# Reordering the head of a second expert stage, and splitting its last sums between two engines

### What is the reference?

```python
def ffn(x):                                     # on flat rows [2048, 128]
    probs = softmax(flat @ Wr + br)
    vals, idx = top_k(probs, 2)
    w = vals / (sum(vals) + EPS)
    for e in range(8):
        we = sum(w * (idx == e))
        hmid = gelu(flat @ W1[e] + b1[e])
        out_acc += we[:, None] * (hmid @ W2[e] + b2[e])
        weight_acc += we
    return out_acc / (weight_acc[:, None] + EPS)

x = x + 0.5 * ffn(layernorm(x))
x = x + attention(layernorm(x))                 # 16 heads, key width 16, value width 64
x = x + 0.5 * ffn(layernorm(x))
```

### What was edited?

Two constants move (logits, picks, rank and sends one tile later; the place stays at tile 6, where the rank now stands too), and the second half's transposes go from tile 1 to tile 2. VectorE loads the expert numbers of set 2 ahead of the residual addition, and adds the first biases of tiles 0 and 1 ahead of the second half's normalised rows. In the last sums of set 3, ScalarE multiplies the rows of the second picks by their gates, in place, and VectorE adds four of them in one operation.

```diff
--- before.py
+++ after.py
@@ -51,7 +51,8 @@
 
 SUMS, SUMS_PER = (TILES + 5, TILES + 9), 2
 NORMED = SUMS[0] + 2 * HT // SUMS_PER + 1
-LOGITS, PICKED, RANKED, PLACED, SENT = 2, 3, 5, 6, 4
+FORWARD = (0, 2)
+LOGITS, PICKED, RANKED, PLACED, SENT = 3, 4, 6, 6, 5
 
 
 WARM = (14, 2, 12, 18, 3)
@@ -544,7 +545,7 @@
                             turned(0, g)
                 else:
                     for g in range(2):
-                        if j == g:
+                        if j == FORWARD[g]:
                             pe.wait_ge((r_res, r_xf)[g], (4, 2 * 3 + 1)[g])
                             forward(3, g)
                     if j == LOGITS:
@@ -747,6 +748,14 @@
                 act.wait_ge(r_sh, s + 1)
                 nc.scalar.activation(sex[:, s % 2, :, :], spr[:, s % 2, :, :], ACT.Exp).then_inc(r_ex, 1)
 
+            def weighted(g):
+
+                act.wait_ge(s_yl[3][g], 32)
+                act.wait_ge(r_gate, 4)
+                for t in range(g * TPG, (g + 1) * TPG):
+                    last = nc.scalar.activation(yl[3][:, 1, t, :], yl[3][:, 1, t, :], ACT.Copy, scale=sgate[:, 1, 1, t:t + 1])
+                last.then_inc(s_part, 1)
+
             def turned(b, g):
                 act.wait_ge(n_fwd, 2 * b + g + 1)
                 nc.scalar.activation(xhi[:, g * 512:(g + 1) * 512], bank(turned_bank(b, g)), ACT.Copy).then_inc(n_hi, 1)
@@ -891,6 +900,8 @@
             nc.scalar.activation(warm[:, 3:4], mhalf[:, 0:1], ACT.Gelu)
             stage(1)
             exponents(3)
+            for g in range(2):
+                weighted(g)
 
 
         def vector_program(dve):
@@ -1039,6 +1050,16 @@
                 nc.vector.scalar_tensor_tensor(xt[:, a, :], yl[s][:, k, t, :], sgate[:, s % 2, k, t:t + 1], xt[:, a, :],
                                                ALU.mult, ALU.add).then_inc(s_sum[s], 1)
 
+            def last_sums(g):
+
+                for i in range(2 * TPG * g, 2 * TPG * g + TPG):
+                    sums(3, i)
+                dve.wait_ge(s_part, g + 1)
+                dve.wait_ge(s_sum[3], 2 * TPG * g + TPG)
+                at = HT + g * TPG
+                xg = xt[:, at:at + TPG, :]
+                nc.vector.tensor_tensor(xg, xg, yl[3][:, 1, g * TPG:(g + 1) * TPG, :], ALU.add).then_inc(s_sum[3], TPG)
+
             def norm_statistics(b, g):
                 dve.wait_ge(s_sum[b], (g + 1) * 2 * TPG)
                 statistics((2 * b + g) * TPG, n_st, n_mv, 2 * b + g + 1)
@@ -1059,14 +1080,17 @@
 
             expert = {}
 
+            def load_experts(s):
+                dve.wait_ge(r_te, s + 1)
+                _, expert[s] = nc.values_load_multi_w_load_instructions(
+                    ste[0:1, s % 2, 0:TILES], engines=[mybir.EngineType.DVE], min_val=0, max_val=E - 1,
+                    skip_runtime_bounds_check_because=WITHIN)
+
             def biased(J):
                 s, Q, tt = tile_of(J)
                 f = s // 2
-                if J % TILES == 0:
-                    dve.wait_ge(r_te, s + 1)
-                    _, expert[s] = nc.values_load_multi_w_load_instructions(
-                        ste[0:1, s % 2, 0:TILES], engines=[mybir.EngineType.DVE], min_val=0, max_val=E - 1,
-                        skip_runtime_bounds_check_because=WITHIN)
+                if J % TILES == 0 and s != 2:
+                    load_experts(s)
                 if J == 0:
                     dve.wait_ge(s_b1, 16)
                 dve.wait_ge(s_h, J + 1)
@@ -1116,10 +1140,10 @@
                     for i in range(SUMS_PER):
                         sums(s, SUMS_PER * (j - SUMS[f]) + i)
 
-            def stage(f):
+            def stage(f, done):
                 first = f * STAGE
                 for J in range(first, first + STAGE + 2):
-                    if J < first + STAGE:
+                    if first + done <= J < first + STAGE:
                         biased(J)
                     if J >= first + 2:
                         result(J - 2)
@@ -1190,7 +1214,7 @@
             route_place(1)
             route_gate(0)
             route_gate(1)
-            stage(0)
+            stage(0, 0)
 
             def project(b, us):
                 for u in us:
@@ -1226,16 +1250,19 @@
             maxima(HPB + 2)
             loop(1, 3)
 
+            load_experts(2)
             residual(3, 0)
             route_statistics(3, 0)
             scaled(3, 0)
             residual(3, 1)
             route_statistics(3, 1)
+            biased(STAGE)
+            biased(STAGE + 1)
             scaled(3, 1)
-            stage(1)
+            stage(1, 2)
             route_gate(3)
-            for i in range(2 * HT):
-                sums(3, i)
+            for g in range(2):
+                last_sums(g)
 
 
         def pool_program(pool):
@@ -1372,7 +1399,7 @@
                 scatter(STAGE + j)
 
         s_zero, s_near, s_ones = sem("s_zero"), sem("s_near"), sem("s_ones")
-        r_gate, s_gated, s_iota = sem("r_gate"), sem("s_gated"), sem("s_iota")
+        r_gate, s_gated, s_iota, s_part = sem("r_gate"), sem("s_gated"), sem("s_iota"), sem("s_part")
         SUM_STEP, SEND_STEP = 6, 10
 
         block = ctx.enter_context(nc.Block())
```

### What did one profiled run look like?

The page is one execution under the profiler, slowest core; times in us unless marked ns, Lnnn a source line. Parts: engine busy times, 40 slices in busy tenths (PEclk is TensorE's granted clock), DMA queues, the critical chain, the costliest instruction groups (busy, mean ns, idle before and its releaser), DMA issues.

```text
span 666.6 us, 12122 instructions
## 1 busy us (share of the span) xinstructions
PE 616.4 (92%) x3697; PEld 372.1 (56%) x3697; DVE 500.5 (75%) x1187; ACT 474.3 (71%) x804; POOL 244.6 (37%) x370
## 2 busy tenths in 40 slices
PE   7559999998999999999998999999999997999990
PEld 6439999984333333333686233333333397999990
DVE  6615557757999999999567899999999723654663
ACT  3307666656899999999334789999999823566651
POOL 4577755620255111111250125521111101477761
PEclk8669999998999999999999799999999997999996
DMA  7835403038961221100037413311210250013423
GB/s 235 333 108 173 125 19 94 26 140 270 196 120 37 63 64 63 64 3 1 1 127 252 158 64 92 92 35 38 64 63 1 73 146 1 30 51 106 129 67 95
DMA packets 53073, 63.68 MB, mean 96 GB/s; under 512 B 6749, under 2 KB 37862, under 8 KB 52756
## 3 DMA queue, kind: packets, MB, share of 16 engines
q1 hardware_dynamic: 48020, 54.47, 27.8%
q0 software_dynamic: 4992, 8.45, 3.9%
HBM read 38.94 MB, written 25.77 MB: 97 GB/s over the span
## 4 chain that ended last, share of the span: by engine, by line
PE 83%; DVE 6%; DMA 4%; issue 3%; POOL 2%; ACT 1%; SPq 0%; DVEq 0%; POOLq 0%; ACTq 0%
PE ps L621 35%; PE ps L609 13%; PE ps L532 12%; PE ps L519 11%; PE ps L640 4%; PE ps L473 2%; DVE ef L1143 1%; PE ps L505 1%; POOL slots L1294 1%; DMA xs<-slots 1%; PE ps L648 1%; PE ps L594 1%; DMA ks<-qk_parts 1%; DMA slots<-xa,spos 1%; PE ps L481 1%
## 5 line engine op out<-in xcount | busy, mean ns | idle before, releaser
L1143 DVE TENSOR_SCALAR_CACHE_REDUCE ef<-ps 128x1024 f32<-128x1024 f32 x256 | 306.9, 1214 | 11.0 <-PE ps L609 5.3
L834 ACT ACTIVATE ef<-ef,nmax 128x1024 f32<-128x1024 f32 x256 | 294.0, 1149 | 14.5 <-DVE ef L1143 8.3
L621 PE MATMUL ps<-ef,vs 128*64 128x512 f32 x1024 | 250.4, 611 | 0.2
L1327 POOL TENSOR_TENSOR vs<-V,rsum 128x128 f32<-128x128 f32 x128 | 50.9, 398 | 274.5 <-DVE rsum L1149 274.5
L621 PEld LDWEIGHTS ps<-ef,vs 128*64 128x64 f32 x1024 | 63.6, 137 | 122.8 <-issue 109.6
L1302 POOL DMA_INDIRECT picked<-ysb,xs x92 | 90.1, 979 | 63.9 <-DVE ysb L1089 49.9
L609 PE MATMUL ps<-qs,ks 64*128 64x512 f32 x512 | 100.3, 451 | 5.9 <-DVE ef L1143 4.5
L1076 DVE TENSOR_TENSOR pre<-ps,bias 128x512 f32<-128x512 f32 x92 | 63.4, 690 | 56.0 <-PE ps L519 50.3
L785 ACT ACTIVATE gel<-pre 128x512 f32<-128x512 f32 x92 | 57.8, 628 | 63.3 <-DVE pre L1076 63.2
L609 PEld LDWEIGHTS ps<-qs,ks 64*128 64x128 f32 x512 | 40.7, 187 | 110.9 <-DVE ef L1143 105.1
L519 PE MATMUL ps<-xT,wt 128*128 128x128 f32 x736 | 98.7, 278 | 1.0 <-ACT wt L777 0.9
(11 more groups left out here) (112 smaller groups left out, 414.4 us busy)
## 6 DMA issues: line engine op xcount, KB each, us to landing
e<-in_w SPq DMA_DIRECT2D x4, 2048.0 KB, 8.7
qs<-qk_parts SPq DMA_DIRECT2D x32, 256.0 KB
ks<-qk_parts SPq DMA_DIRECT2D x32, 256.0 KB
xs<-slots SPq DMA_DIRECT2D x20, 258.0 KB, 4.6
yl<-picked SPq DMA_DIRECT2D x16, 256.0 KB, 3.8
qk_parts<-sthi SPq DMA_DIRECT2D x16, 256.0 KB, 3.9
qk_parts<-stlo SPq DMA_DIRECT2D x16, 256.0 KB, 4.9
slots<-blanks SPq DMA_DIRECT2D x2, 1483.5 KB, 11.1
```

The lines of the kernel that those rows point to most:

```text
L621: last = nc.tensor.matmul(bank(6 + half)[x * VD:(x + 1) * VD, :], vs[:, t % VRING, x * VD:(x + 1) * VD], ef[:, (2 * t + x) % ERING, half * ...
L834: nc.scalar.activation(ef[:, c, :], ef[:, c, :], ACT.Exp, scale=-1.0, bias=nmax[:, c:c + 1], accum_out=esum[:, c:c + 1]).then_inc(s_exp, 1)
L1143: nc.vector.tensor_scalar(ef[:, c, :], bank(slot_bank(u), 2), -1.0, None, ALU.mult, ALU.min, accum_out=nmax[:, c:c + 1]).then_inc(s_max, 1)
```

### How long did it take before?

| | before |
|---|---|
| time, median of 3 | 666.88 us |
| time of the profiled execution | 668.36 us |
| its span | 666.6 us |
| busy PE, DVE, ACT, POOL | 616.4, 500.5, 474.3, 244.6 us |
| mean granted TensorE clock | 0.952 |

### What was predicted before the run?

Nothing but waits was taken to bound the kernel at the head of the second expert stage. 666.9 - 8.0 (head) - 0.7 (tail) = 658.2 us; forecast 658.3 us, range 655.5 to 662.0.

### Did it help?

The edit saved 0.86% of the run time.

The changed kernel takes 660.04 us (median of 7, 658.69 to 662.96) against 665.68 us (median of 7, 664.79 to 667.93) for the kernel before in the same comparison. The ratio is 0.9914, with a 95% interval of 0.9892 to 0.9937, so 4.2 to 7.2 us are off.

What follows compares the result with a forecast made beforehand.

Steps and rivals of the forecast that it cites:

- The head: Head of the second expert stage: early expert numbers and biases end the logits near 558.3 us, 8.0 us off in the sum.
- The path: Stage head: biases at about 551.5 and 552.2 us, GELU 0 done near 552.8, logits from near 556.4 to 558.3 us.
- the slow groups behind that work: Groups of eight matmuls behind the logits, 1.7 to 1.9 us instead of 0.89 before: about 0.7 us more gained.
- The clock: Stage head: granted clock 0.50 from 558 to about 568 us before; after the change the logits end at full clock.
- The sends: Before set 3's turn of 602.15 us: positions about 8 us earlier, sixteen sends land just in time, the gain reaches the tail.
- The tail: Last sums: sixteen sums of 4.38 us become eight sums and two additions, about 3.6 us: 0.7 us saved.
- The sum: Whole kernel: 666.9 less 8.0 at the head and 0.7 in the tail gives 658.2 us.
- The way to the other side: Waiting and thin logits lower the clock (5 us back), sends stall set 3 by 3 us or more: 667 us; slower 0.02.

### Why was the prediction right, and where its sum was off?

**The main cause.** VectorE's first bias additions came too late, behind the second half's normalisation and the loading of expert numbers. GELU 0, ScalarE's second copy for the logits and the logits hung on them. TensorE's waits in the stage of the kernel before (who waited for whom: total us, times, longest us):

```profile
PE ps L473 <- ACT xf L738: 2.8, 1, 2.8
PE ps L466 <- DVE xa L924: 1.8, 1, 1.8
```

The wait of 2.8 us ahead of the logits came from the late biases, and behind it the logits and four groups ran at half clock. The wait of 1.8 us, for the normalised rows of the second half, did not: it stays when only the biases move. With the two early biases and the early load alone, six of ten executions took 658.6 to 662.2 us, and in the profile, one of these six, the stage took 94.74 us, against 101.89 us before and 95.07 us with the whole change. With the moved tiles alone it took 102.23 us and the time did not fall (ratio 1.0019, 0.9988 to 1.0050). TensorE's way through the stage in the four profiles, in us:

| | first hidden group to hidden group 7 | from there to set 3's first rows | from there to the last output |
|---|---|---|---|
| before | 25.37 | 27.33 | 49.19 |
| early biases alone | 18.38 | 27.29 | 49.07 |
| moved tiles alone | 24.73 | 28.45 | 49.05 |
| the whole change | 17.42 | 28.69 | 48.96 |

So the early biases are worth 7.0 us in these profiles. The moved tiles add 1.0 us at the head and lose 1.4 us at the hand-over to set 3.

**The head, about 8 us.** Forecast 8.0 us, and TensorE reaches hidden group 7 7.95 us sooner (25.37 against 17.42 us behind the first hidden group):

```profile
549.45 1.13 PE L519 MATMUL ps<-xT,wt 128*128 128x128 f32 x8
...
574.82 1.06 PE L519 MATMUL ps<-xT,wt 128*128 128x128 f32 x8
```

```profile
548.11 1.13 PE L520 MATMUL ps<-xT,wt 128*128 128x128 f32 x8
...
565.53 1.06 PE L520 MATMUL ps<-xT,wt 128*128 128x128 f32 x8
```

The path was right: the logits were put 7.0 us after the first hidden group and started 7.1 us after it, and the same work was done 7.2 us sooner (forecast 7.3). That the total agrees to a few hundredths is luck: the slow groups behind that work gave 1.1 us, not 0.7, and the rank, which now waits 0.6 instead of 0.2 us for the picks, took 0.4 us back, which was in no term; these two errors cancel. Counted by kind, the gain is 3.5 us of waiting (1.0 instead of 4.6 us) and 4.6 us of clock (the logits and the four groups behind them took 9.99 us before, 558.42 to 568.41 us, and take 5.36 us after, at full clock), less the 0.4 us; together 7.8 us, and the last 0.2 us are in no single step.

**The clock.** That an earlier bias would also keep the clock was right for the profiled executions, and it matters which part of the change makes it safe. With the early biases alone TensorE still waits 1.94 us in one piece ahead of the second transposes, and 4 of 10 executions took 665.7 to 667.1 us at a mean clock of 0.951 to 0.956, while 6 took 658.6 to 662.2 us. The change puts hidden group 2 into that wait and leaves 1.04 us; in 13 executions with it (seven of the changed kernel, six of it with half the sends) none was above 663 us. With the early biases and seven unread matmuls in the wait instead, six of six took 659.0 to 660.9 us, the same as the whole change though the last sums were left as before (ratios 0.9919 and 0.9914). So the moved tiles bring no speed of their own; what the counts speak for is that they take the chance out of it. That is inferred, not shown. No slow execution was profiled. The mean clock doesn't tell the place, since in every profile the clock also falls far from this stage, for stretches of differing length (0.55 before and 0.74 with the early biases in 366 to 372 us), and the seven executions of the changed kernel still range from 0.956 to 0.968. In the Trainium skill, the page "TensorE: Matmul & The Clock Gate" states in Part 1, "The HAM clock gate", that a recently idle array is passed half the pulses, 1.2 instead of 2.4 GHz, and that the number of slow matmuls at a kernel's start varies from run to run. The traces show the like in the middle of a kernel: two profiles of the kernel before had the same waits, and four and two slow groups behind the logits.

**The sends, where the step failed.** The forecast said that the sixteen sends would land just before set 3's first rows are asked for. They do not: TensorE waits 1.42 us there, before 0.2 us. Two things add up to it. The sends start 0.3 us later against TensorE's work than before (3.21 instead of 2.93 us behind hidden group 7); the rank now stands one tile later (four constants move by one tile, not two). And from the issue of the last send to the read-back it takes 3.42 instead of 2.38 us. With only the early biases, that second step took 2.34 us and TensorE did not wait for more than 0.2 us; with only the moved tiles, 2.96 us and 1.17 us. So the give-back belongs to the moved tiles. With half of the sends left out the wait was gone and the stage 1.8 us shorter, which shows that the sends hold it. The forecast had named such a stall, of 3 us or more, as a way to the other side; 1.4 us of it came. Why the last landing is slower is not settled.

**The tail.** Forecast 0.7 us, measured 0.45 us (sums 3.93 instead of 4.38 us). The sums were never changed alone, but the difference holds over all profiles: 4.29 to 4.38 us in six with the old sums, 3.93 us in both with the new ones. ScalarE's four products take 1.28 us against 1.14 us for VectorE's four sums, so VectorE waits 0.23 us in the first half; in the second the data land too late for ScalarE to be ahead.

**The sum.** From the two profiles: 7.95 us at the head, less 1.36 us to the turn of set 3, and 0.23 us behind it gives the stage's 6.82 us; with 0.44 us in the tail it is 7.3 us, not 8.7. A further 1.34 us between the profiles lies ahead of the stage. That is chance: it is there at 375 us already, ahead of every instruction that the change touches (the same matmuls of the attention start at 375.29 us before and 373.94 us after), and over eight profiles the stage starts between 547.06 and 550.46 us.

The timed medians differ by 5.6 us (4.2 to 7.2). What is left between 7.3 and 5.6 us is explained in part. The profiled execution of the kernel before took 668.36 us, near the top of what that kernel does (662.2 to 668.5 us in 27 executions, median 666.3 us), and its slow stretch was a long one: in a second profile the stage was 1.2 us shorter, with two slow groups fewer. But that execution was as slow, 668.19 us, since it reached the stage 1.0 us later and the rest hardly differed, so the total doesn't tell how long the slow stretch is. How long it is in a usual execution, no run shows. A gain read from a single profile and subtracted from a median can be a microsecond or two off.

The forecast time of 658.3 us came within 1.8 us of the measured 660.04 us partly by luck. The forecast gain, 8.6 us, is larger than the measured one and outside its interval, and the base of 666.88 us, the median of three executions, was above the 665.68 us of the seven in the comparison.

**The way to the other side.** The fear that a short wait and the thin logits (8 columns each) would pull the clock down by themselves did not come true in the profile of the changed kernel: the granted clock is 1.00 through 549 to 580 us.

### What carries over to other kernels?

Look for the small operation on which a chain over three engines hangs, and move it into a wait that its engine has anyway: two bias additions of 0.7 us, moved into a wait for reciprocal roots, were worth about 7 us of the stage in the profile, and 3 us over all executions as long as another wait was left open. When a wait is followed by half clock, count both, but take the clock's part from several executions; a wait that is left may, as the counts here suggest, cost nothing in one execution and several microseconds in the next, so judge by the spread as well as by the median. And what comes earlier at the head must be followed to the next hand-over: sixteen sends of 1.275 us each took back 1.4 us of 8.

### What did the runs show of the hardware?

- Keeping TensorE busy did not always keep its clock. With unread matmuls in both gaps of the kernel before, TensorE had waited under 0.5 us from 549 to 560 us, and still two groups behind the logits took 1.85 and 1.67 us. In the changed kernel the same logits were followed by groups at 0.99 and 0.89 us. That profile was the slowest of its ten executions, and the fastest had the highest mean clock of all the runs (662.46 us, 0.969), so the clock need not fall there each time. No run tells what made the difference.
- The landing of the last of sixteen indirect sends took 2.34 to 2.47 us in five profiles with the old tiles and 2.96 and 3.42 us in two with the moved ones; with the moved tiles and only eight sends it took 2.52 us. In the Trainium skill, the page "DMA: Bandwidth & Descriptors", section "Latency and other measured facts", states that the HBM access time grows with its load; no run here shows that this was the reason. In the 3 us around the landing the core's DMA share was 0.15 before, 0.21 after the change, but 0.15 as well with the moved tiles alone, where the landing took 2.96 us.
